# Edge payloads scattered from 128 partitions instead of 125 in a two-layer graph kernel

## The chip, the cores and the metric

One core of a Trainium2 chip runs the whole kernel. The metric is the device time of one execution in microseconds; of the kernel before it is 2751.93 us (median of 3 runs, 2751.85 to 2754.9).

## What is computed

A graph of N = 3125 nodes (256 features each) and E = 53125 edges, sorted by `dst`, passes through two layers. Each layer adds a graph convolution and a mixing layer to the nodes, and then a mixture of eight experts, two for each node. The part that matters here is the first layer's edge attention, and the sums over edges of the second:

```python
e = exp(leaky_relu(el[src] + er[dst]))          # per edge and head
w = e / max(segment_sum(e, src), eps)[src]
heads = [segment_sum(w[:, h] * x[dst], src) for h in range(4)]
# second layer: per edge, summed at the same src
time = segment_sum(relu(edge_attr @ W_time.T + b_time), src)
```

Every edge carries 32 attribute values. All sums go by `src`, while the edges come sorted by `dst`, so the kernel first sorts the edges by the tile of nodes that their `src` lies in.

## The kernel before, in words

The 3125 nodes are T = 25 tiles of P = 125. The kernel runs in stages with a barrier between them: the front stage, edge aggregation, the finish of the graph attention, the first experts, the second layer's keys and values and its update, the second experts, and the combination.

The change lies in the front stage (`front`, tiles named `A_...`). The edges lie on 125 partitions with EC = 425 on each. SP loads `src` and `dst` (L375, L376), writes empty payloads to the array `slots` in DRAM (L381, eight stores), loads the nodes and the weights, and then the attributes of each round of EU = 25 edge columns into one of two buffers of `pay` (L403). It issues all of these in this order from one queue. A round's attribute load waits until the scatters of two rounds earlier, from the same buffer, have landed.

DVE turns `src` into a tile number (L450 to L462), compares it with all 25 tile numbers (L167), runs a scan over the result (L171) and reduces per tile (`bins_vector`). Two matmuls (`bins_tensor`) add up over the partitions. From this come a position for each edge and its row in `slots`, first for 50 columns and then for the others (L201, L205, L211 to L216); then a map from slot tiles to node tiles (L222, L225). Only after that does DVE normalise the nodes, and with PE and ACT build the attention table and run the first layer's mixing and its MLP (up to L538). All of that is independent of the scatters.

POOL makes constants, waits for the first 50 columns' row numbers and for the filled slots, and then runs 17 rounds. In each it copies the edges' ends and row numbers to the round's buffers (L435, L436), waits for the attributes, and issues 25 indirect DMAs (L441). Each writes one edge column: one payload row of 34 values (136 bytes) from each partition to a row of `slots` given by `ids`. Rounds from the third on also wait for all row numbers (`s_rows`). At the end POOL waits until all scatters have landed, and the stage's barrier follows.

The edge stage (`edge_aggregation`, tiles `D_...`) then reads `slots` in order, four slot tiles of 128 at a time (L757), and POOL gathers the table rows of each edge's `dst` (L777, 128 rows in each indirect DMA). The experts' gathers and scatters are L1322 and L1330, of 128 rows each too.

```python
for u in range(EU):
    gp.indirect_dma_start(g["slots"], bass.IndirectOffsetOnAxis(ap=ids[:, b, u:u + 1], axis=0),
                          pay[:, b, u, :], None).then_inc(s_scat[b], 16)
```

Of the kernel before, what the change touches and what calls it, by code (L numbers as in the profile page):

```python
# [41 lines left out]
H1 = 682  # L42
H1C = 6
EPS = 1e-5
assert T * P == N and EC * P == E and EC % (2 * EU) == EU and ET % 4 == 0
assert (E + T * (SLOT - 1)) // SLOT <= ET and (N * TOPK + NE * (SLOT - 1)) // SLOT == FT
EVEN = P // 16 * 16
SPANS = ((0, EVEN), (EVEN, P))
# [102 lines left out]


def bins_buffers(st, B, C, room=0):
    onehot = st.sb("onehot", [P, max(B * C, room)])
    return dict(
        onehot_flat=onehot, onehot=onehot[:, 0:B * C].rearrange("p (b c) -> p b c", b=B), cum=st.sb("cum", [P, B, C]), cnt=st.sb("cnt", [P, B + 1]),
        part=st.sb("part", [P, B]), tot=st.sb("tot", [P, B]), toti=st.sb("toti", [P, B], I32),
        pad=st.sb("pad", [P, B]), start=st.sb("start", [P, B + 1]), posf=st.sb("posf", [P, C]),
        done=st.sem("bin_done"), counted=st.sem("bin_counted"), summed=st.sem("bin_summed"))


def bins_vector(v, k, bin_of, number, one, B, C, psum, parts, rows, map_out, map_n, tile_at, two, wide, ready):
# [1 line left out]


    oh, cum, cnt, done = k["onehot"], k["cum"], k["cnt"], k["done"]
    v.tensor_tensor(oh[:, :, :], bin_of.unsqueeze(1).broadcast_to([P, B, C]),  # L167
                    number[0:P, 0:B].unsqueeze(2).broadcast_to([P, B, C]), ALU.is_equal).then_inc(done, 1)
    v.wait_ge(done, 1)

    v.tensor_tensor_scan(cum[:, :, :].rearrange("p b c -> p (b c)"), one[0:P, 0:1].broadcast_to([P, B * C]),  # L171
                         oh[:, :, :].rearrange("p b c -> p (b c)"), 0.0, ALU.mult, ALU.add).then_inc(done, 1)
    v.memset(cnt[:, 0:1], 0.0).then_inc(done, 1)
    v.wait_ge(done, 3)
# [2 lines left out]
    v.tensor_tensor(k["part"][:, :], cnt[:, 1:B + 1], cnt[:, 0:B], ALU.subtract).then_inc(k["counted"], 1)  # L177

    v.wait_ge(k["summed"], 1)
    v.tensor_scalar(k["toti"][:, :], psum[0:P, B:2 * B], float(SLOT - 1), None, ALU.add).then_inc(done, 1)  # L180
    v.wait_ge(done, 5)
    v.tensor_scalar(k["toti"][:, :], k["toti"][:, :], 7, 7, ALU.logical_shift_right,
                    ALU.logical_shift_left).then_inc(done, 1)
# [1 line left out]
    v.tensor_copy(k["pad"][:, :], k["toti"][:, :]).then_inc(done, 1)  # L185
    v.memset(k["start"][:, 0:1], 0.0).then_inc(done, 1)
    v.wait_ge(done, 8)
    v.tensor_tensor_scan(k["start"][:, 1:B + 1], one[0:P, 0:1].broadcast_to([P, B]), k["pad"][:, :], 0.0,
                         ALU.mult, ALU.add).then_inc(done, 1)
    v.wait_ge(done, 9)  # L190

    v.tensor_tensor(k["tot"][:, :], psum[0:P, 0:B], k["start"][:, 0:B], ALU.add).then_inc(done, 1)
    v.wait_ge(done, 10)
    v.scalar_tensor_tensor(out=k["tot"][:, :], in0=k["tot"][:, :], scalar=-1.0, in1=cnt[:, 0:B],
                           op0=ALU.add, op1=ALU.subtract).then_inc(done, 1)
# [1 line left out]
    n = 11  # L197
# [33 lines left out]
def bins_tensor(pe, k, before, ones, B, psum):  # L231

    pe.wait_ge(k["counted"], 1)
    pe.matmul(psum[0:P, 0:B], before[0:P, 0:P], k["part"][:, :], start=True, stop=True)
    pe.matmul(psum[0:P, B:2 * B], ones[0:P, 0:P], k["part"][:, :], start=True, stop=True).then_inc(k["summed"], 1)


def tile_of(x, t):
# [54 lines left out]
def front(nc, a, g):  # L293
# [3 lines left out]

    bank = g["bank"]
    table_rows = g["table"].rearrange("(t p) f -> t p f", p=P)
    attr = a["edge_attr_32"].rearrange("(p c) f -> p c f", c=EC)  # L300
    slots_pf = g["slots"].rearrange("(p t) f -> p (t f)", p=SLOT)
    FILLS = 8
    ROUNDS = EC // EU
    MC = MLP // 128
    with Stage(nc, "A") as st:
        src_i = st.sb("src_i", [P, EC], I32)
        dst_i = st.sb("dst_i", [P, EC], I32)
        src_f = st.sb("src_f", [P, EC])
        own = st.sb("own_tile", [P, EC])
        ends = st.sb("ends", [P, EC, 2], I32)  # L310
        k = bins_buffers(st, T, EC, ET * (T - 1))
        pos_i = st.sb("pos_i", [P, EC], I32)
        lane_i = st.sb("lane_i", [P, EC], I32)
        tile_i = st.sb("tile_i", [P, EC], I32)
        row_i = st.sb("row_i", [P, EC], I32)
        narrow = st.sb("narrow", [1, ET])
        fill = st.sb("fill", [128, ET // FILLS, PAY])
        pay = st.sb("pay", [P, 2, EU, PAY])
        ids = st.sb("ids", [P, 2, EU], I32)
        w72 = st.sb("w72", [128, KC, TAB + NH])  # L320
        wT = st.sb("wT", [HD, D])
        wlrT = st.sb("wlrT", [HD, 2 * NH])
# [18 lines left out]
        c0 = st.sb("c0", [128, KC, D])  # L341
        c0_row = st.sb("c0_row", [1, D])

        x1 = k["cum"][:, :, :].rearrange("p b c -> p (b c)")[:, 0:T * D].rearrange("p (t f) -> p t f", f=D)
        mv1 = st.sb("mv1", [P, T, 2])
        rstd1 = st.sb("rstd1", [P, T])
        lnT = st.sb("lnT", [128, 2, KC])
# [2 lines left out]
        fc2 = st.sb("fc2", [128, MC, D])  # L350
        fb2 = st.sb("fb2", [1, D])
        gT = st.sb("gT", [128, 2, MC, P])
        s_edges, s_w, s_x, s_wm = st.sem("edges"), st.sem("weights"), st.sem("x_loaded"), st.sem("mix_weights")
        s_const, s_ones = st.sem("const"), st.sem("ones")
        s_fill, s_filled = st.sem("fill"), st.sem("filled")
        s_rows, s_ends = st.sem("rows_ready"), st.sem("round_ends")
        s_go, s_own = st.sem("round_go"), st.sem("own_row")
        s_attr, s_scat = st.sems("attr_loaded"), st.sems("scattered")
# [13 lines left out]

        @block.sync
        def _(sp):
            sp.dma_start(src_i[:, :], a["src"].rearrange("(p c) -> p c", c=EC)).then_inc(s_edges, 16)  # L375
            sp.dma_start(dst_i[:, :], a["dst"].rearrange("(p c) -> p c", c=EC)).then_inc(s_edges, 16)  # L376

            sp.wait_ge(s_fill, 3)
            w = ET // FILLS * PAY
            for q in range(FILLS):  # L380
                sp.dma_start(slots_pf[:, q * w:(q + 1) * w],  # L381
                             fill[:, :, :].rearrange("p t f -> p (t f)")).then_inc(s_filled, 16)
            sp.dma_start(g["x"][:, :, :], a["x"].rearrange("(t p) f -> p t f", p=P)).then_inc(s_x, 16)
# [14 lines left out]
            for dst, src in mix:
                sp.dma_start(dst, src).then_inc(s_wm, 16)

            def load(n, r, b):
                wait_count(sp, s_scat[b], r * (16 * EU))
                sp.dma_start(pay[:, b, :, 0:AT], attr[:, bass.ds(n * EU, EU), :]).then_inc(s_attr[b], 16)  # L403
            over_rounds(sp, load, ROUNDS // 2, 2, ROUNDS % 2)

        @block.gpsimd
        def _(gp):
# [22 lines left out]
            def scatter(n, r, b):  # L430
                if not isinstance(r, int):
                    gp.wait_ge(s_rows, 2)

                wait_count(gp, s_scat[b], r * (16 * EU))
                gp.tensor_copy(pay[:, b, :, AT:PAY].bitcast(I32), ends[:, bass.ds(n * EU, EU), :]).then_inc(s_ends, 1)  # L435
                gp.tensor_copy(ids[:, b, :], row_i[:, bass.ds(n * EU, EU)]).then_inc(s_ends, 1)  # L436
                gp.wait_ge(s_ends, n * 2 + 2)
                gp.wait_ge(s_attr[b], r * 16 + 16)
                gp.sem_inc(s_go, 1)
                for u in range(EU):  # L440
                    gp.indirect_dma_start(g["slots"], bass.IndirectOffsetOnAxis(ap=ids[:, b, u:u + 1], axis=0),  # L441
                                          pay[:, b, u, :], None).then_inc(s_scat[b], 16)
            over_rounds(gp, scatter, ROUNDS // 2, 2, ROUNDS % 2)
            gp.wait_ge(s_scat[0], (ROUNDS // 2 + 1) * 16 * EU)
# [268 lines left out]
def edge_aggregation(nc, a, g, w_in):  # L713
# [1362 lines left out]
```

## Time and profile before

| what | value |
|---|---|
| median of 3 runs | 2751.93 us |
| the profiled execution | 2757.35 us |
| its span, first to last instruction | 2755.6 us |
| mean granted TensorE clock, share of full speed | 0.867 |
| PE matmul busy | 2072.6 us (75%) |
| DVE busy | 1073.9 us (39%) |
| ACT busy | 660.9 us (24%) |
| POOL busy | 1328.0 us (48%), 1253 instructions |

The shares are means over the span, and the stages differ: which engine sets the length of one is read from the stage's own windows and timeline. An indirect DMA issued by POOL shows as a busy instruction of POOL; the movement of the data itself isn't in that time. Where a row ends in "issue", the engine waited for nothing that the profile shows.

### The profile page before, as it was taken

Reading aid. Unit: us, or ns where it says so; the run is one execution under the profiler, and the core shown is the slowest. Engines: PE = TensorE matmul, PEld = TensorE weight load, DVE = VectorE, ACT = ScalarE, POOL = GpSimd, SP = SyncE. Lnnn points to the kernel's source line nnn. Section 1 sums busy time; section 2 is a strip of 40 time slices with the busy share of each in tenths; the row PEclk is TensorE's granted clock in tenths of the full one; section 3 lists DMA queues with packets and bytes.
Section 4 is the critical chain, followed back from the end, with each engine's and each line's share of the span. In section 5 each row is a group of like instructions: output and inputs, shape, how many; then the busy total and the mean of one; then the engine's idle time right before and its main releaser. Section 6 shows DMA issues by size and latency. Waiting matters only on the chain. (4 is left out here: it accounts for less than half of the span.)

```text
span 2755.6 us, 37141 instructions
## 1 busy us (share of the span) xinstructions
PE 2072.6 (75%) x10427; PEld 1575.3 (57%) x10428; DVE 1073.9 (39%) x2122; ACT 660.9 (24%) x2059; POOL 1328.0 (48%) x1253
## 2 busy tenths in 40 slices
PE   0277688500199999999548999994999789999991
PEld 0153377400176666666447999994456667777771
DVE  8711311000176666666764222221765521111113
ACT  0020133200022222222321333331544112222220
POOL 0877777777677777777601333332312012222220
PEclk9985599855599999999857999997999589999996
DMA  6121111111222222222332111112600400011015
GB/s 209 22 33 20 21 24 23 23 19 23 54 47 53 47 53 54 46 53 46 15 113 91 34 38 34 38 34 77 210 21 0 128 23 30 30 33 32 30 29 145
DMA packets 166961, 141.73 MB, mean 51 GB/s; under 512 B 87112, under 2 KB 142517, under 8 KB 166787
## 3 DMA queue, kind: packets, MB, share of 16 engines
q1 hardware_dynamic: 121963, 84.69, 11.0%
q0 software_dynamic: 38432, 52.44, 9.6%
q10 hardware_dynamic: 6520, 4.05, 0.5%
q8 instruction: 21, 0.34, 0.1%
q14 instruction: 25, 0.20, 0.0%
HBM read 100.61 MB, written 40.01 MB: 51 GB/s over the span
## 5 line engine op out<-in xcount | busy, mean ns | idle before, releaser
L441 POOL DMA_INDIRECT slots<-A_pay,A_ids x425 | 517.2, 1217 | 153.2 <-issue 144.6
L777 POOL DMA_INDIRECT D_hg<-table,D_pay x440 | 468.8, 1066 | 139.5 <-issue 133.5
L1330 POOL DMA_INDIRECT ys<-E_y,M_place x112 | 126.9, 1133 | 613.3 <-DVE E_y L1530 355.4
L861 PE MATMUL bank<-D_val,D_hot 128*125 128x325 f32 x880 | 282.0, 444 | 2.1 <-DVE D_val L812 2.1
L1486 PE MATMUL bank<-W_w_in,E_xT 128*128 x896 | 269.1, 453 | 0.1
L822 DVE TENSOR_TENSOR G_agg<-G_agg,bank 125x325 f32 x440 | 215.9, 491 | 53.4 <-DVE G_agg L822 20.5
L1376 PEld LDWEIGHTS bank<-E_xT,E_w 128*128 128x128 f32 x1792 | 211.3, 194 | 2.8
L1486 PEld LDWEIGHTS bank<-W_w_in,E_xT 128*128 128x128 f32 x896 | 166.8, 191 | 78.1 <-issue 2.6
L1376 PE MATMUL bank<-E_xT,E_w 128*128 128x128 f32 x1792 | 211.4, 277 | 0.0
L1322 POOL DMA_INDIRECT E_xt<-xn_rows,M_token x112 | 123.2, 1100 | 181.3 <-SPq L107 145.3
L1389 PE MATMUL bank<-M_w_out,E_hT 128*128 x896 | 202.8, 380 | 0.8 <-DVE E_y L1411 0.8
L868 PE MATMUL bank<-ident,D_attr 128*128 128x128 f32 x110 | 30.4, 276 | 220.3 <-ACT D_attr L916 220.3
L861 PEld LDWEIGHTS bank<-D_val,D_hot 128*125 128x125 f32 x880 | 159.4, 191 | 48.6 <-DVE D_val L812 2.6
L1522 DVE TENSOR_TENSOR E_h<-E_h,bank 128x341 f32<-128x341 f32 x112 | 52.1, 507 | 345.5 <-ACT E_h L1544 345.5
L1429 ACT ACTIVATE E_hT<-bank,M_b 128x128 f32<-128x128 f32 x448 | 121.6, 383 | 267.1 <-PE bank L1376 267.1
L1389 PEld LDWEIGHTS bank<-M_w_out,E_hT 128*128 128x128 f32 x896 | 166.1, 190 | 21.3 <-issue 1.2
L1505 PE MATMUL bank<-M_w_out,E_hT 128*128 (+1 forms) x672 | 165.2, 388 | 1.2 <-ACT E_hT L1552 1.2
L868 PEld LDWEIGHTS bank<-ident,D_attr 128*128 128x128 f32 x110 | 15.5, 141 | 233.1 <-ACT D_attr L916 222.2
L1505 PEld LDWEIGHTS bank<-M_w_out,E_hT 128*128 128x128 f32 (+1 forms) x672 | 122.9, 189 | 42.2 <-issue 20.0
L812 DVE TENSOR_TENSOR D_val<-D_hg,D_val 128x1024 f32<-128x1024 f32 x110 | 134.3, 1221 | 1.5 <-ACT D_val L919 1.5
L1411 DVE TENSOR_TENSOR E_y<-bank,M_b 128x256 f32<-128x256 f32 x56 | 23.8, 425 | 274.6 <-PE bank L1389 274.6
L879 PEld LDWEIGHTS bank<-el,D_hotT 125*128 125x128 f32 x880 | 109.4, 195 | 33.8 <-issue 33.7
(329 smaller groups left out, 3198.6 us busy)
## 6 DMA issues: line engine op xcount, KB each, us to landing
W_w_in<-in_L_ffn_w_T SPq DMA_DIRECT2D x32, 341.0 KB
W_w_in<-in_L_ffn_W_T SPq DMA_DIRECT2D x16, 512.0 KB
M_w_out<-in_L_ffn_W_T SPq DMA_DIRECT2D x8, 1024.0 KB
slots<-A_fill SPq DMA_DIRECT2D x8, 935.0 KB, 11.5
D_pay<-slots SPq DMA_DIRECT2D x110, 68.0 KB, 1.9
D_hg<-table,D_pay POOLq DMA_INDIRECT x440
slots<-A_pay,A_ids POOLq DMA_INDIRECT x425
A_pay<-in_edge_attr SPq DMA_DIRECT2D x17, 390.6 KB
```

The costliest lines, as they stand in the source:

```text
L441: gp.indirect_dma_start(g["slots"], bass.IndirectOffsetOnAxis(ap=ids[:, b, u:u + 1], axis=0), pay[:, b, u, :], None).then_inc(s_scat[b], 16)
L777: gp.indirect_dma_start(hg[:, b, j, :], None, g["table"], bass.IndirectOffsetOnAxis(ap=pay[:, b, j, AT + 1:PAY].bitcast(I32), axis=0)).the ...
L812: v.tensor_tensor(val[:, p, :, 0:O_W].rearrange("p j (h f) -> p j h f", h=NH), hg[:, b, :, 0:HD].unsqueeze(2).broadcast_to([128, G, NH, HD ...
L822: v.tensor_tensor(tile_of(agg, window[j]), tile_of(agg, window[j]), bank[4 + j][0:P, 0:VW], ALU.add).then_inc(s_agg, 1)
L861: pe.matmul(bank[4 + j][0:P, 0:VW], hot[:, b % VR, j, :], val[:, b % VR, j, :], start=True, stop=True).then_inc(s_main, 1)
L1322: gp.indirect_dma_start(xt[:, t % 2, :], None, g["xn"], bass.IndirectOffsetOnAxis(ap=token[:, t:t + 1], axis=0)).then_inc(s_x[t % 2], 16)
L1330: gp.indirect_dma_start(g["ys"], bass.IndirectOffsetOnAxis(ap=place[:, t:t + 1], axis=0), y[:, t % 2, :], None).then_inc(s_st[t % 2], 16)
L1376: mm = pe.matmul(hb[b][m // 4][:, m % 4 * 128:(m % 4 + 1) * 128], w1[:, b, c, m * 128:(m + 1) * 128], xT[:, b, c, :], start=c == 0, stop=c ...
L1389: mm = pe.matmul(yb[:, 0:D], hT[:, b, n, :], w_out["t"][:, bass.ds(e, 1), n, :].rearrange("p o f -> p (o f)"), start=n == 0, stop=n == HC - 1)
L1429: o = act.activation(hT[:, b, n, :], hb[b][n // 4][:, n % 4 * 128:(n % 4 + 1) * 128], ACT.Relu, bias=tile_of(w_out["b1"], e)[:, n:n + 1])
L1486: mm = pe.matmul(HB[n][:, 0:half], xT[:, b, c, :], w_in["t"][:, bass.ds(e * KC + c, 1), n * half:(n + 1) * half].rearrange("p o f -> p (o ...
L1505: mm = pe.matmul(yb[:, 0:D], hT[0:w, b, n, :], w_out["t"][0:w, bass.ds(e, 1), n, :].rearrange("p o f -> p (o f)"), start=n == 0, stop=n == ...
```

## The change

The edges are laid out on EP = 128 partitions. EM = 415 columns are full (53120 edges); the ER = 5 edges that are left form one more column, 415, on partitions 0 to 4. A round still takes 25 columns; the last round takes 15 full columns and the one of 5, so there are 416 scatters: 415 of 128 rows and one of 5. `src` and `dst` are loaded in two parts each. The last column is first set on DVE (`src` to N, `dst` to 0), so that the lanes without an edge fall in no tile; SP waits for that (`s_none`) before it issues the two small loads, and DVE starts when all four have landed. The arrays and operations of `bins_vector` and `bins_tensor` go over 128 partitions and 416 columns. Outside the front stage nothing changes.

```diff
-EC = E // P
+EP = 128
+EM = E // EP
+ER = E - EM * EP
+EC = EM + 1
...
-    attr = a["edge_attr_32"].rearrange("(p c) f -> p c f", c=EC)
+    attr = a["edge_attr_32"][0:EP * EM, :].rearrange("(p c) f -> p c f", c=EM)
+    attr_rest = a["edge_attr_32"][EP * EM:E, :]
...
-    ROUNDS = EC // EU
+    ROUNDS = EM // EU + 1
+    LAST = EM - (ROUNDS - 1) * EU
...
-            sp.dma_start(src_i[:, :], a["src"].rearrange("(p c) -> p c", c=EC)).then_inc(s_edges, 16)
-            sp.dma_start(dst_i[:, :], a["dst"].rearrange("(p c) -> p c", c=EC)).then_inc(s_edges, 16)
+            for ends_of, name in ((src_i, "src"), (dst_i, "dst")):
+                sp.dma_start(ends_of[:, 0:EM], a[name][0:EP * EM].rearrange("(p c) -> p c", c=EM)).then_inc(s_edges, 16)
+            sp.wait_ge(s_none, 2)
+            for ends_of, name in ((src_i, "src"), (dst_i, "dst")):
+                sp.dma_start(ends_of[0:ER, EM:EC], a[name][EP * EM:E].unsqueeze(1)).then_inc(s_edges, 16)
...
-                sp.dma_start(pay[:, b, :, 0:AT], attr[:, bass.ds(n * EU, EU), :]).then_inc(s_attr[b], 16)
+                if isinstance(n, int) and n == ROUNDS - 1:
+                    sp.dma_start(pay[:, b, 0:LAST, 0:AT], attr[:, n * EU:EM, :]).then_inc(s_attr[b], 16)
+                    sp.dma_start(pay[0:ER, b, LAST, 0:AT], attr_rest).then_inc(s_attr[b], 16)
+                else:
+                    sp.dma_start(pay[:, b, :, 0:AT], attr[:, bass.ds(n * EU, EU), :]).then_inc(s_attr[b], 16)
...
-                for u in range(EU):
-                    gp.indirect_dma_start(g["slots"], bass.IndirectOffsetOnAxis(ap=ids[:, b, u:u + 1], axis=0),
-                                          pay[:, b, u, :], None).then_inc(s_scat[b], 16)
+                for u in range(w):
+                    lanes = ER if ending and u == LAST else EP
+                    gp.indirect_dma_start(g["slots"], bass.IndirectOffsetOnAxis(ap=ids[0:lanes, b, u:u + 1], axis=0),
+                                          pay[0:lanes, b, u, :], None).then_inc(s_scat[b], 16)
...
         def _(v):
-            v.wait_ge(s_edges, 32)
+            v.memset(src_i[:, EM:EC], N).then_inc(s_none, 1)
+            v.memset(dst_i[:, EM:EC], 0).then_inc(s_none, 1)
+            v.wait_ge(s_edges, 64)
```

## Rows read from the trace of the kernel before

**Rows 1.** A window in which POOL works alone; columns as the heading row names them.
```profile
core 0: us, PE busy (x) PEld busy (x) DVE busy (x) ACT busy (x) POOL busy (x), PEclk, DMA share, GB/s
600.00:700.00 100.00, 0.00 (x0) 0.00 (x0) 0.00 (x0) 0.00 (x0) 78.14 (x72) 0.50 0.17 20
```

**Rows 2.** POOL's groups: busy us, mean ns, then idle us before them and its releasers.
```profile
L441 POOL DMA_INDIRECT slots<-A_pay,A_ids x425 | 517.2, 1217 | 153.2 <-issue 144.6 <-POOL A_ids L436 8.7
```

**Rows 3.** POOL's timeline: start us, duration us, instruction, idle before it.
```profile
68.08 1.39 POOL L441 DMA_INDIRECT slots<-A_pay,A_ids  x1 [13.11 <-issue]
...
71.26 1.18 POOL L441 DMA_INDIRECT slots<-A_pay,A_ids  x1 [0.30 <-issue]
...
86.32 11.86 POOL L441 DMA_INDIRECT slots<-A_pay,A_ids  x1 [0.30 <-issue]
...
116.05 0.24 POOL L435 COPY A_pay<-A_ends 125x50 int32<-125x50 int32 x1
117.38 1.25 POOL L441 DMA_INDIRECT slots<-A_pay,A_ids  x1 [0.96 <-POOL A_ids L436]
...
730.28 1.19 POOL L441 DMA_INDIRECT slots<-A_pay,A_ids  x1 [0.30 <-issue]
736.23 0.24 POOL L769 IOTA D_row_no<- 128x125 f32 x1 [4.76 <-POOLq L111]
...
744.74 0.94 POOL L777 DMA_INDIRECT D_hg<-table,D_pay  x1 [0.30 <-issue]
```

**Rows 4.** DVE's timeline in the front stage.
```profile
7.21 0.38 DVE L450 CAST A_src_f<-A_src_i 125x425 f32<-125x425 int32 x1 [7.07 <-DMA A_dst_i<-in_dst]
9.76 11.23 DVE L167 TENSOR_TENSOR A_onehot<-A_own_tile,bin_no 125x10625 f32<-125x10625 f32 x1
21.02 22.30 DVE L171 TENSOR_TENSOR_SCAN A_cum<-ones,A_onehot 125x10625 f32<-125x10625 f32 x1
54.30 13.09 DVE L201 SCALAR_TENSOR_TENSOR A_cum<-A_cum,A_tot,A_onehot 125x375 f32<-125x375 f32 x25 [0.15 <-DVE A_row_i L216]
85.96 11.15 DVE L222 TENSOR_TENSOR A_onehot<-tile_at,A_start 1x10560 f32<-1x10560 f32 x1 [0.15 <-DVE A_row_i L216]
526.01 0.42 DVE L538 TENSOR_TENSOR x_nodes<-x_nodes,bank 125x256 f32<-125x256 f32 x1 [2.65 <-PE bank L641]
```

**Rows 5.** The four lines with indirect DMAs: duration ns min/median/max, first and last start us.
```profile
L441 POOL DMA_INDIRECT slots<-A_pay,A_ids x425: 1182/1187/11859, 68.1 to 730.3; - x142
L777 POOL DMA_INDIRECT D_hg<-table,D_pay x440: 940/944/1941, 742.2 to 1343.8; - x147
L1322 POOL DMA_INDIRECT E_xt<-xn_rows,M_token x112: 944/970/1562, 1476.9 to 2671.4; - x112
L1330 POOL DMA_INDIRECT ys<-E_y,M_place x112: 969/987/2006, 1496.8 to 2700.1; - x112
```

**Rows 6.** SP's DMA issues, in order of time.
```profile
0.82 0.39 SPq L375 DMA_DIRECT2D A_src_i<-in_src  x1
1.27 0.28 SPq L376 DMA_DIRECT2D A_dst_i<-in_dst  x1
2.66 8.31 SPq L381 DMA_DIRECT2D slots<-A_fill  x8
...
11.97 34.64 SPq L384 DMA_DIRECT2D A_w<-in_L_gnn_W  x1
...
54.27 11.35 SPq L403 DMA_DIRECT2D A_pay<-in_edge_attr  x2
```

**Rows 7.** Windows of the fills, of the load of x_nodes, of the first payload.
```profile
16.00:18.00 2.00, 0.00 (x0) 0.00 (x0) 2.00 (x1) 0.00 (x0) 0.00 (x0) 1.00 1.01 419
30.00:40.00 10.00, 0.00 (x0) 0.00 (x0) 10.00 (x1) 0.00 (x0) 0.00 (x0) 1.00 0.34 121
62.00:64.00 2.00, 0.00 (x0) 0.00 (x0) 2.00 (x5) 0.00 (x0) 0.00 (x0) 1.00 0.43 68
```

**Rows 8.** The page's DMA issues: size of one, median us to landing.
```profile
D_pay<-slots SPq DMA_DIRECT2D x110, 68.0 KB, 1.9
```

More of the change, by code:

```diff
@@ L44 @@
 EPS = 1e-5
-assert T * P == N and EC * P == E and EC % (2 * EU) == EU and ET % 4 == 0
+assert T * P == N and 0 < ER < EP and EM // EU == 16 and ET % 4 == 0
 assert (E + T * (SLOT - 1)) // SLOT <= ET and (N * TOPK + NE * (SLOT - 1)) // SLOT == FT
@@ L153, in bins_buffers @@
 def bins_buffers(st, B, C, room=0):
-    onehot = st.sb("onehot", [P, max(B * C, room)])
+    onehot = st.sb("onehot", [EP, max(B * C, room)])
     return dict(
-        onehot_flat=onehot, onehot=onehot[:, 0:B * C].rearrange("p (b c) -> p b c", b=B), cum=st.sb("cum", [P, B, C]), cnt=st.sb("cnt", [P, B + 1]),
-        part=st.sb("part", [P, B]), tot=st.sb("tot", [P, B]), toti=st.sb("toti", [P, B], I32),
-        pad=st.sb("pad", [P, B]), start=st.sb("start", [P, B + 1]), posf=st.sb("posf", [P, C]),
+        onehot_flat=onehot, onehot=onehot[:, 0:B * C].rearrange("p (b c) -> p b c", b=B), cum=st.sb("cum", [EP, B, C]), cnt=st.sb("cnt", [EP, B + 1]),
+        part=st.sb("part", [EP, B]), tot=st.sb("tot", [EP, B]), toti=st.sb("toti", [EP, B], I32),
+        pad=st.sb("pad", [EP, B]), start=st.sb("start", [EP, B + 1]), posf=st.sb("posf", [EP, C]),
         done=st.sem("bin_done"), counted=st.sem("bin_counted"), summed=st.sem("bin_summed"))
@@ L166, in bins_vector @@
     oh, cum, cnt, done = k["onehot"], k["cum"], k["cnt"], k["done"]
-    v.tensor_tensor(oh[:, :, :], bin_of.unsqueeze(1).broadcast_to([P, B, C]),
-                    number[0:P, 0:B].unsqueeze(2).broadcast_to([P, B, C]), ALU.is_equal).then_inc(done, 1)
+    v.tensor_tensor(oh[:, :, :], bin_of.unsqueeze(1).broadcast_to([EP, B, C]),
+                    number[0:EP, 0:B].unsqueeze(2).broadcast_to([EP, B, C]), ALU.is_equal).then_inc(done, 1)
     v.wait_ge(done, 1)
-    v.tensor_tensor_scan(cum[:, :, :].rearrange("p b c -> p (b c)"), one[0:P, 0:1].broadcast_to([P, B * C]),
+    v.tensor_tensor_scan(cum[:, :, :].rearrange("p b c -> p (b c)"), one[0:EP, 0:1].broadcast_to([EP, B * C]),
                          oh[:, :, :].rearrange("p b c -> p (b c)"), 0.0, ALU.mult, ALU.add).then_inc(done, 1)
@@ L179, in bins_vector @@
     v.wait_ge(k["summed"], 1)
-    v.tensor_scalar(k["toti"][:, :], psum[0:P, B:2 * B], float(SLOT - 1), None, ALU.add).then_inc(done, 1)
+    v.tensor_scalar(k["toti"][:, :], psum[0:EP, B:2 * B], float(SLOT - 1), None, ALU.add).then_inc(done, 1)
     v.wait_ge(done, 5)
@@ L187, in bins_vector @@
     v.wait_ge(done, 8)
-    v.tensor_tensor_scan(k["start"][:, 1:B + 1], one[0:P, 0:1].broadcast_to([P, B]), k["pad"][:, :], 0.0,
+    v.tensor_tensor_scan(k["start"][:, 1:B + 1], one[0:EP, 0:1].broadcast_to([EP, B]), k["pad"][:, :], 0.0,
                          ALU.mult, ALU.add).then_inc(done, 1)
     v.wait_ge(done, 9)
-    v.tensor_tensor(k["tot"][:, :], psum[0:P, 0:B], k["start"][:, 0:B], ALU.add).then_inc(done, 1)
+    v.tensor_tensor(k["tot"][:, :], psum[0:EP, 0:B], k["start"][:, 0:B], ALU.add).then_inc(done, 1)
     v.wait_ge(done, 10)
@@ L233, in bins_tensor @@
     pe.wait_ge(k["counted"], 1)
-    pe.matmul(psum[0:P, 0:B], before[0:P, 0:P], k["part"][:, :], start=True, stop=True)
-    pe.matmul(psum[0:P, B:2 * B], ones[0:P, 0:P], k["part"][:, :], start=True, stop=True).then_inc(k["summed"], 1)
+    pe.matmul(psum[0:EP, 0:B], before[0:EP, 0:EP], k["part"][:, :], start=True, stop=True)
+    pe.matmul(psum[0:EP, B:2 * B], ones[0:EP, 0:EP], k["part"][:, :], start=True, stop=True).then_inc(k["summed"], 1)
 def tile_of(x, t):
@@ L299, in front @@
     table_rows = g["table"].rearrange("(t p) f -> t p f", p=P)
-    attr = a["edge_attr_32"].rearrange("(p c) f -> p c f", c=EC)
+    attr = a["edge_attr_32"][0:EP * EM, :].rearrange("(p c) f -> p c f", c=EM)
+    attr_rest = a["edge_attr_32"][EP * EM:E, :]
     slots_pf = g["slots"].rearrange("(p t) f -> p (t f)", p=SLOT)
     FILLS = 8
-    ROUNDS = EC // EU
+    ROUNDS = EM // EU + 1
+    LAST = EM - (ROUNDS - 1) * EU
     MC = MLP // 128
     with Stage(nc, "A") as st:
[L306 to L310, printed above, removed]
+        src_i = st.sb("src_i", [EP, EC], I32)
+        dst_i = st.sb("dst_i", [EP, EC], I32)
+        src_f = st.sb("src_f", [EP, EC])
+        own = st.sb("own_tile", [EP, EC])
+        ends = st.sb("ends", [EP, EC, 2], I32)
         k = bins_buffers(st, T, EC, ET * (T - 1))
[L312 to L315, printed above, removed]
+        pos_i = st.sb("pos_i", [EP, EC], I32)
+        lane_i = st.sb("lane_i", [EP, EC], I32)
+        tile_i = st.sb("tile_i", [EP, EC], I32)
+        row_i = st.sb("row_i", [EP, EC], I32)
         narrow = st.sb("narrow", [1, ET])
         fill = st.sb("fill", [128, ET // FILLS, PAY])
-        pay = st.sb("pay", [P, 2, EU, PAY])
-        ids = st.sb("ids", [P, 2, EU], I32)
+        pay = st.sb("pay", [EP, 2, EU, PAY])
+        ids = st.sb("ids", [EP, 2, EU], I32)
         w72 = st.sb("w72", [128, KC, TAB + NH])
@@ L342, in front @@
         c0_row = st.sb("c0_row", [1, D])
-        x1 = k["cum"][:, :, :].rearrange("p b c -> p (b c)")[:, 0:T * D].rearrange("p (t f) -> p t f", f=D)
+        x1 = k["cum"][0:P, :, :].rearrange("p b c -> p (b c)")[:, 0:T * D].rearrange("p (t f) -> p t f", f=D)
         mv1 = st.sb("mv1", [P, T, 2])
@@ L352, in front @@
         gT = st.sb("gT", [128, 2, MC, P])
-        s_edges, s_w, s_x, s_wm = st.sem("edges"), st.sem("weights"), st.sem("x_loaded"), st.sem("mix_weights")
+        s_none, s_edges, s_w, s_x, s_wm = st.sem("no_edges"), st.sem("edges"), st.sem("weights"), st.sem("x_loaded"), st.sem("mix_weights")
         s_const, s_ones = st.sem("const"), st.sem("ones")
@@ L434, in scatter @@
                 wait_count(gp, s_scat[b], r * (16 * EU))
[L435 to L436 removed]
+                ending = isinstance(n, int) and n == ROUNDS - 1
+                w = LAST + 1 if ending else EU
+                gp.tensor_copy(pay[:, b, 0:w, AT:PAY].bitcast(I32), ends[:, bass.ds(n * EU, w), :]).then_inc(s_ends, 1)
+                gp.tensor_copy(ids[:, b, 0:w], row_i[:, bass.ds(n * EU, w)]).then_inc(s_ends, 1)
                 gp.wait_ge(s_ends, n * 2 + 2)
[L438 removed]
+                gp.wait_ge(s_attr[b], r * 16 + (32 if ending else 16))
                 gp.sem_inc(s_go, 1)
[L440 to L442 removed]
+                for u in range(w):
+                    lanes = ER if ending and u == LAST else EP
+                    gp.indirect_dma_start(g["slots"], bass.IndirectOffsetOnAxis(ap=ids[0:lanes, b, u:u + 1], axis=0),
+                                          pay[0:lanes, b, u, :], None).then_inc(s_scat[b], 16)
             over_rounds(gp, scatter, ROUNDS // 2, 2, ROUNDS % 2)
[L444 removed]
+            gp.wait_ge(s_scat[0], ROUNDS // 2 * 16 * EU + 16 * (LAST + 1))
             gp.wait_ge(s_scat[1], ROUNDS // 2 * 16 * EU)
```

## The prediction, made before the result was known
> **What bounds the kernel now.** I first read the page's slices: around a quarter of the time PE stands still while POOL works on at an even share. The windows show it bare: from 600 to 700 us PE, DVE and ACT run nothing, while POOL issues scatters [rows 1]. The chain of waits covers only the very end of the span and says nothing of this stretch, so I went on to POOL's groups and its timeline. The group of L441 holds 517.2 us busy and 153.2 us idle in 425 scatters [rows 2]. The first starts at 68.08, the last at 730.28 and lasts 1.19, and POOL's next work, in the edge stage, is at 736.23 [rows 3]. So the chain runs from 68.08 to 731.47, 663.4 us. DVE's last instruction of the front stage ends at 526.43 [rows 4], over 200 us earlier: the scatters alone set the end of that stage, and all later work starts behind it.
>
> **What one scatter costs.** Two scatters follow each other in 1.18 us plus a gap of 0.30 [rows 3]. One is odd: it starts at 86.32 and lasts 11.86, beside L222 on DVE, which runs from 85.96 to 97.11 [rows 3, 4]. I take that as a stall of 11.86 - 1.19 = 10.67 us. Without it L441's busy time is 506.5 us, 1.192 each; the rest of the chain, 663.4 - 517.2 = 146.2 us, is 0.344 for each scatter, and holds the 0.30 gaps and the copies of a round (116.05 to 117.38 where a plain gap would be 0.30).
>
> **The scatters of the change.** 16 rounds of 25 and one of 16 make 416, nine fewer. At the old price that is 9 x 1.536 = 13.8 us. But each now takes 128 lanes, and the trace has no scatter of 136-byte rows from 128 lanes. Its other three indirect transfers all have 128 lanes: the gather L777 of 272-byte rows has a median of 944 ns, the gather L1322 of 1 KB rows 970, the scatter L1330 of 1 KB rows 987, and L441 with its 125 lanes and the shortest rows 1187 [rows 5]. Per lane that is 7.4 to 7.7 ns against 9.5. Neither row length (longest where it is cheaper) nor direction (17 ns between L1330 and L1322) explains the surplus; the lane count that isn't a whole number of sixteens is what sets L441 apart. Bounds: 944 below; above, 1187 x 128 / 125 = 1215, if the price goes by lanes. I take 944 + 17 = 960, by the row nearest in row length plus the difference of the directions. With the 5 ns that L441's mean lies above its median the scatters cost 416 x 0.965 = 401.4 us. The gap of L777 is the same 0.30 as L441's [rows 3], so the rest stays at 416 x 0.344 = 143.1. L222 is untouched, so the stall stays: 10.7. Together 555.2 us in place of 663.4. Each further ns on a scatter is 0.42 us. The last scatter has 5 lanes; its price can't be off by more than one scatter, about 1 us.
>
> **The start of the chain.** The first scatter needs row numbers from DVE, filled slots and its payload. DVE begins at 7.21, when both edge lists have landed [rows 4], issued at 0.82 and 1.27 [rows 6]. A 125-partition load goes at 121 GB/s with a DMA share of 0.34, about five engines of the 16 (x_nodes, the stretch 30 to 40), a 128-partition store at 419 with 1.01 (the fills) [rows 7]. If the edge lists, 415 KB, go from the one rate to the other, 3.4 us become 1.0, and DVE begins 2.4 earlier. Against this stand SP's wait for two column memsets, which DVE can run at once as it has nothing before 7.21, and two loads of 5 words, on which DVE's new wait (for 64) now ends. SP issues them behind the lists, in about 0.3 each, before the fills, which it starts at 2.66 once POOL's memsets are done, so no queue behind it is late. A load lands 1.9 after its issue (D_pay) [rows 8]: 1.55 + 0.6 + 1.9 = 4.05, within the 4.8 that is left. Were the price 2 us higher, it would eat this gain and no more. The bins run over 10400 columns in place of 10625: 11.23 + 22.30 us less 2.1% is 0.7 [rows 4]; the two matmuls and small operations don't change. So row numbers come 3.1 earlier, and L201's second part, 13.09 us over 375 columns, now 366, ends at about 67.39 - 3.1 - 0.3 = 64.0.
>
> The payload load is issued at 54.27 [rows 6], behind x_nodes, whose drain holds SP from 11.97 to 46.61 and which the change leaves at 125 partitions. So its issue doesn't move. Its 391 KB flow at 68 GB/s in the stretch 62 to 64 [rows 7], 5.7 us; on 16 engines in place of five at most 218 GB/s, 1.9 us. That gives 68.08 - 3.8 = 64.3. Both reckonings end near 64, so I take 64.2, 3.9 less, between 0 (another cause holds it) and 8 (it lands as soon as the weights ahead of it have). The later payload loads have a round, 25 x 1.3 us, to land in, and the extra load of the last round with its wait for 32 has the same cover; if that failed, it would cost its 1.9 us once.
>
> **The sum.** The chain ends at 64.2 + 555.2 = 619.4, not 731.5: 112 us less. DVE's other front work ends at 526, and so stays 93 us ahead of it. What follows is unchanged: the edges keep their order within a partition and across partitions, so slots, gathers and the edge stage are the same but for five edges. The profiled execution took 2757.35 us (span 2755.6); it becomes 2645. The median is 5.4 below the profiled one, so 2751.9 - 112.1 = 2640 us.
>
> **The rivals.**
> *The price goes by lanes or stays with the short row.* L441's surplus belongs to 136-byte rows; a scatter costs 1.187 to 1.215. Then 416 x (1.192 to 1.220) + 143.1 + 10.7 = 650 to 661 us, the chain ends at 714 to 725, and the time is 2734 to 2746. For it: no row has this shape. Against it: 1 KB rows cost less than 136-byte ones. A page speaks for it: the Trainium skill, Perfetto Trace Analysis, section "DMA Instruction — SWDGE (GPSIMD)", says that what a profile shows of such an instruction ends when the last descriptor has been generated. The edges, and so the descriptors, stay 53,125; a price by descriptors gives 1.215 us and 2746. The trace agrees in part only, since its prices per lane are 7.4 and 9.5 ns.
> *Half of it.* A scatter costs about 1.07 because the surplus is shared by lanes and row length: 2640 + 110 x 0.42 = 2686. Only the lack of a row speaks for it.
> *More DMA engines per scatter, and slower.* If POOL pays for each DMA engine that a scatter uses, going from five to sixteen raises the price. If all 243 ns of L441 above L777 were five engines' price, 49 each, sixteen would cost 0.944 + 0.78 = 1.72 us, the chain 416 x 2.07 + 10.7 = 872, and the time 2751.9 - 3.9 + 872 - 663.4 = 2957. It decides from (663.4 + 3.9 - 10.7) / 416 - 0.344 = 1.234 us a scatter on. Against it: the three 128-lane rows are cheaper. The Trainium skill, DMA: Bandwidth & Descriptors, section "Why a DMA increments its semaphore by 16 and not by 1", has a transfer use the largest count up to 16 that divides its partitions, five for 125 and sixteen for 128; the loads agree (share 0.34 and 1.01), and no row here shows it for a scatter.
>
> **How the numbers follow.** The low price: 0.80; by lanes or row: 0.11; half: 0.05; slower by engines: 0.02; the remaining 0.02 for a chain ended by something the trace doesn't show. Within the likeliest case 944 to 987 is -7 to +11 us, the start 4 either way, so 2625 to 2657. For 8 in 10 I go down to 2622 and up to 2694, through the case of half; by lanes or row stays outside. A measurement of this kernel tells 0.2%, 5.5 us, from no change: faster 0.95 (all but a price at the top of the lanes case, the slower rival and the rest), within 0.2% 0.02, slower 0.03.
>
> **What would show it.** L441's group: 416 instructions, median 0.94 to 0.99. First scatter near 64, DVE's first cast near 4.8, POOL's first edge-stage instruction near 624. One scatter of about 11.6 us beside L222. The edge stage no shorter or longer than before. A median near 1.2 refutes the main step; a shorter chain with an unmoved edge stage would mean that it didn't set the end.

## The result and the profile after

The changed kernel takes 2635.15 us (median of 4 runs, 2628.17 to 2637.55) beside 2753.41 us of the kernel before, a ratio of 0.9563 with a 95% interval of 0.954 to 0.9586. That is 118 us less; 112 were forecast, and a time of 2640 us. The profiled execution took 2636.38 us, its span 2634.7.

First the groups with indirect DMAs on the page, the counterpart of [rows 2]:

```profile
L794 POOL DMA_INDIRECT D_hg<-table,D_pay x440 | 470.4, 1069 | 139.4 <-issue 133.5
L456 POOL DMA_INDIRECT slots<-A_pay,A_ids x416 | 411.9, 990 | 146.1 <-issue 121.7
```

From the views of the two lines, the durations in ns (min/median/max) with first and last start, for [rows 5]:

```profile
L456 POOL DMA_INDIRECT slots<-A_pay,A_ids x416: 867/958/11544, 61.8 to 614.4; - x139
L794 POOL DMA_INDIRECT D_hg<-table,D_pay x440: 940/944/1969, 624.6 to 1227.9; - x147
```

POOL's timeline around the chain's start, its stall and its end, for [rows 3]:

```profile
61.77 2.69 POOL L456 DMA_INDIRECT slots<-A_pay,A_ids  x1 [10.54 <-DMA A_pay<-in_edge_attr]
64.77 0.95 POOL L456 DMA_INDIRECT slots<-A_pay,A_ids  x1 [0.30 <-issue]
66.03 0.96 POOL L456 DMA_INDIRECT slots<-A_pay,A_ids  x1 [0.31 <-issue]
...
81.18 11.54 POOL L456 DMA_INDIRECT slots<-A_pay,A_ids  x1 [0.30 <-issue]
93.03 0.96 POOL L456 DMA_INDIRECT slots<-A_pay,A_ids  x1 [0.30 <-issue]
...
613.10 0.96 POOL L456 DMA_INDIRECT slots<-A_pay,A_ids  x1 [0.30 <-issue]
614.36 0.87 POOL L456 DMA_INDIRECT slots<-A_pay,A_ids  x1 [0.30 <-issue]
618.74 0.24 POOL L786 IOTA D_row_no<- 128x125 f32 x1 [3.51 <-POOLq L114]
```

A scatter of 128 lanes now takes 0.96 us where one of 125 took 1.19, with the same gap of 0.30; the last one, of 5 lanes, takes 0.87. The edge stage begins at 618.74 in place of 736.23, 117.5 us earlier. The remaining 3.4 of the span's 120.9 us lie behind the front stage. The gather L794, which sets much of the edge stage's work on POOL, has kept its median of 944 ns.

DVE's timeline, for [rows 4], and SP's issues, for [rows 6]:

```profile
4.21 0.52 DVE L467 CAST A_src_f<-A_src_i 128x416 f32<-128x416 int32 x1 [3.22 <-DMA A_dst_i<-in_dst]
6.86 10.99 DVE L170 TENSOR_TENSOR A_onehot<-A_own_tile,bin_no 128x10400 f32<-128x10400 f32 x1
50.57 12.85 DVE L204 SCALAR_TENSOR_TENSOR A_cum<-A_cum,A_tot,A_onehot 128x366 f32<-128x366 f32 x25 [0.15 <-DVE A_row_i L219]
63.45 15.44 DVE L208 TENSOR_REDUCE A_posf<-A_cum 128x366 f32<-128x9150 f32 x1
80.75 11.15 DVE L225 TENSOR_TENSOR A_onehot<-tile_at,A_start 1x10560 f32<-1x10560 f32 x1 [0.15 <-DVE A_row_i L219]
521.31 0.42 DVE L555 TENSOR_TENSOR x_nodes<-x_nodes,bank 125x256 f32<-125x256 f32 x1 [2.65 <-PE bank L658]
```

```profile
12.21 32.33 SPq L392 DMA_DIRECT2D A_w<-in_L_gnn_W  x1
...
52.96 6.59 SPq L415 DMA_DIRECT2D A_pay<-in_edge_attr  x2
```

DVE begins 3.0 us earlier and its last front work ends at 521.7, still 93 us ahead of POOL's last scatter. The first scatter lasts 2.69 us and ends at 64.46, one microsecond behind L204's last operation (63.42); the stall beside L225 ends at 92.72, 0.8 behind L225. In between, 11 scatters run and a twelfth begins beside the reduction L208, which lasts 15.44 us, and none of them is held. These three facts are what the later experiments take up.

### The profile page after: what moved, and what is told of

Its sections match the earlier page's. It is cut to its first block and busy times, and to the rows that moved or that the text cites. A ratio compares the mean times of both kernels' runs of the same rounds, so it can differ in the third digit from the quotient of the medians.

```text
span 2634.7 us, 37137 instructions
## 1 busy us (share of the span) xinstructions
PE 2069.7 (79%) x10427; PEld 1573.7 (60%) x10428; DVE 1071.1 (41%) x2124; ACT 660.7 (25%) x2059; POOL 1223.6 (46%) x1244
## 5 line engine op out<-in xcount | busy, mean ns | idle before, releaser
L794 POOL DMA_INDIRECT D_hg<-table,D_pay x440 | 470.4, 1069 | 139.4 <-issue 133.5
L456 POOL DMA_INDIRECT slots<-A_pay,A_ids x416 | 411.9, 990 | 146.1 <-issue 121.7
L896 PE MATMUL bank<-el,D_hotT 125*128 x880 | 110.4, 249 | 1.6 <-ACT D_hotT L939 1.6
```

The lines of the kernel that those rows point to most:

```text
L794: gp.indirect_dma_start(hg[:, b, j, :], None, g["table"], bass.IndirectOffsetOnAxis(ap=pay[:, b, j, AT + 1:PAY].bitcast(I32), axis=0)).the ...
L896: mm = pe.matmul(bank[3][:, j * NH:(j + 1) * NH], hotT[:, b % 2, j, :], tile_of(g["el"], window[j]), start=True, stop=True)
```

## The experiments

All are edits of the changed kernel. The line numbers of the scatter are L456 to L466, by kernel.

**125 of the 128 lanes.** The layout, the loads and the count of scatters stay; the payloads of three partitions are left out.

```diff
-                    lanes = ER if ending and u == LAST else EP
+                    lanes = ER if ending and u == LAST else 125
```

> The changed kernel, but each full scatter sends 125 of its 128 lanes (the payloads of three partitions are left out). Same 416 scatters, same layout, same loads. Theory A (a lane count that isn't a whole number of sixteens makes POOL's scatter dear): its median goes from 0.958 back to about 1.187 us, the front stage grows by 415 x 0.229 = 95 us, POOL's first edge-stage instruction is at about 714, and the time is about 2730 us. Theory B (the gain came with the layout of 128 partitions or with POOL's price for a lane): the median is 0.958 x 125 / 128 = 0.936 or stays at 0.958, and the time is 2626 to 2636 us.

```profile
L456 POOL DMA_INDIRECT slots<-A_pay,A_ids x416: 871/1187/11546, 61.8 to 711.7; - x139
```

```profile
716.10 0.24 POOL L786 IOTA D_row_no<- 128x125 f32 x1 [3.57 <-POOLq L114]
```

The median is 1187 ns again, to the nanosecond that of [rows 5], and the edge stage begins at 716.10. The time is 2737.04 us, a ratio of 0.9926 (0.9903 to 0.9949). So 97.4 of the 117.5 us come from the lane count of a scatter, and 20.1 from everything else. Of these, nine scatters at the old price are 13.8, the earlier start is 4.8 by the second scatter (64.99 here), and the time between the last scatter and the next stage is 1.2 shorter, 4.76 before and 3.57 here. The second scatter of the kernel before:

```profile
69.78 1.18 POOL L441 DMA_INDIRECT slots<-A_pay,A_ids  x1 [0.31 <-issue]
```

Theory B is out: neither the layout alone nor a price for each lane makes the scatter cheap.

**A ladder of lane counts.** Each round scatters 25 columns with these numbers of lanes, and leaves the other payloads out.

```diff
+LADDER = [128, 128, 127, 127, 126, 126, 125, 125, 124, 124, 122, 120, 120, 116, 113, 112, 112, 104, 96, 96, 80, 64, 64, 48, 16]
...
-                    lanes = ER if ending and u == LAST else EP
+                    lanes = ER if ending and u == LAST else LADDER[u]
```

> The changed kernel, but the 25 scatters of a round send 128, 128, 127, 127, 126, 126, 125, 125, 124, 124, 122, 120, 120, 116, 113, 112, 112, 104, 96, 96, 80, 64, 64, 48 and 16 lanes, in this order (the other payloads are left out). Theory A1 (anything but a whole number of sixteens pays a surplus of about 0.23 us): 127 to 113 and 104 lanes take 1.1 to 1.2 us, while 128, 112, 96, 80, 64, 48 and 16 lie on a falling line from 0.958. Theory A2 (the price goes by the number of DMA engines, the largest divisor of the lane count up to sixteen): 120 lanes (fifteen engines) and 126 (fourteen) are nearly as cheap as 128, while 127 (one), 122 (two) and 124 (four) are as dear as 125 (five) or dearer. Theory B (by lanes alone): all lie on one line through 0.958 at 128, 0.936 at 125 and 0.84 at 112.

One round on POOL's timeline, in the order of the list; the rows shown have 128, 127, 126, 125, 124, 122, 120, 116, 113, 112, 80 and 16 lanes:

```profile
308.38 0.98 POOL L457 DMA_INDIRECT slots<-A_pay,A_ids  x1 [0.30 <-issue]
309.66 2.55 POOL L457 DMA_INDIRECT slots<-A_pay,A_ids  x1 [0.30 <-issue]
...
315.37 0.97 POOL L457 DMA_INDIRECT slots<-A_pay,A_ids  x1 [0.30 <-issue]
...
317.94 1.18 POOL L457 DMA_INDIRECT slots<-A_pay,A_ids  x1 [0.30 <-issue]
...
320.90 1.32 POOL L457 DMA_INDIRECT slots<-A_pay,A_ids  x1 [0.30 <-issue]
...
324.15 1.66 POOL L457 DMA_INDIRECT slots<-A_pay,A_ids  x1 [0.30 <-issue]
326.11 1.00 POOL L457 DMA_INDIRECT slots<-A_pay,A_ids  x1 [0.30 <-issue]
...
328.70 1.27 POOL L457 DMA_INDIRECT slots<-A_pay,A_ids  x1 [0.30 <-issue]
330.28 2.36 POOL L457 DMA_INDIRECT slots<-A_pay,A_ids  x1 [0.30 <-issue]
332.94 0.94 POOL L457 DMA_INDIRECT slots<-A_pay,A_ids  x1 [0.30 <-issue]
...
339.17 0.90 POOL L457 DMA_INDIRECT slots<-A_pay,A_ids  x1 [0.30 <-issue]
...
343.97 0.85 POOL L457 DMA_INDIRECT slots<-A_pay,A_ids  x1 [0.30 <-issue]
```

The 127 lanes are the dearest and 126 cost no more than 128. A surplus for a broken sixteen (A1) is refuted by 126 and 120, and a price by lanes (B) by 127. What fits is A2 with a price: divide the lanes by their largest divisor up to sixteen, and a scatter takes about 0.85 us and 13.4 ns for each row of that share. 127 and 113 have no such divisor but one: 0.85 + 127 x 0.0134 = 2.55 and 0.85 + 113 x 0.0134 = 2.36. For 122, 61 rows: 1.67; for 125, 25 rows: 1.19; for 128, 8 rows: 0.96; for 16 lanes, one row: 0.86. The worst of the list is 124 (31 rows: 1.27 by the formula, 1.32 measured). The 0.85 and 13.4 are fitted to these rows, for scatters of 136 bytes a lane. The place in the list doesn't make the price: two scatters of one count in a row differ by 0.02 us at most, and 125 lanes cost here what they cost in the run above (1.18 and 1.187). The Trainium skill, DMA: Bandwidth & Descriptors, section "Why a DMA increments its semaphore by 16 and not by 1", says that a DMA uses the largest number of engines, up to 16, that divides the slowest dimension of both its access patterns; the prices agree with that division. That engines are what is counted isn't seen here, only the price.

**The edge lists on 125 partitions and 3.** Only the loads of `src` and `dst` go back to the old width.

```diff
-                sp.dma_start(ends_of[:, 0:EM], a[name][0:EP * EM].rearrange("(p c) -> p c", c=EM)).then_inc(s_edges, 16)
+                for lo, hi in ((0, 125), (125, EP)):
+                    sp.dma_start(ends_of[lo:hi, 0:EM], a[name][lo * EM:hi * EM].rearrange("(p c) -> p c", c=EM)).then_inc(s_edges, 16)
...
-            v.wait_ge(s_edges, 64)
+            v.wait_ge(s_edges, 96)
```

> The changed kernel with each edge list's main load cut in two, 125 partitions and 3, so that the larger part goes on as few DMA engines as before. DVE's first cast moves from 4.21 back to about 7.2, and the end of L204's second part from 63.42 to about 66.4. Theory C (a DVE stretch of operations with two inputs keeps POOL's first scatter from ending): the first scatter still starts near 61.8 but lasts to about 67.4, 5.6 us in place of 2.69, and the stage ends 3 us later, near 621.7, and the time grows by 3 us over the changed kernel. Theory D (the payload load alone sets the start): the second scatter stays near 64.8 and the stage's end at 618.7.

POOL's timeline, then DVE's and SP's:

```profile
64.06 3.79 POOL L457 DMA_INDIRECT slots<-A_pay,A_ids  x1 [9.45 <-DMA A_pay<-in_edge_attr]
68.15 0.96 POOL L457 DMA_INDIRECT slots<-A_pay,A_ids  x1 [0.30 <-issue]
...
623.09 0.24 POOL L787 IOTA D_row_no<- 128x125 f32 x1 [3.58 <-POOLq L114]
```

```profile
53.95 12.85 DVE L204 SCALAR_TENSOR_TENSOR A_cum<-A_cum,A_tot,A_onehot 128x366 f32<-128x366 f32 x25 [0.15 <-DVE A_row_i L219]
```

```profile
11.95 34.80 SPq L393 DMA_DIRECT2D A_w<-in_L_gnn_W  x1
...
54.56 7.23 SPq L416 DMA_DIRECT2D A_pay<-in_edge_attr  x2
```

DVE's first cast is at 7.72, and L204 ends at 66.80. The first scatter ends at 67.85, again 1.05 behind it, and the second starts at 68.15, 3.4 later than in the changed kernel: theory C. The first one's start isn't where it was (64.06 in place of 61.77), since SP is held for 34.80 us behind the nodes' load in place of 32.33 and issues the payload at 54.56 in place of 52.96. So the wide load of the edge lists also brought the payload's issue forward. The stage ends 4.35 us later, and the time of the one run is 2645.69 us; beyond the 4.35 the trace of one run can't say which part of that is due to the edit.

**The payload on 125 partitions and 3.**

```diff
-                    sp.dma_start(pay[:, b, :, 0:AT], attr[:, bass.ds(n * EU, EU), :]).then_inc(s_attr[b], 16)
+                    for lo, hi in ((0, 125), (125, EP)):
+                        sp.dma_start(pay[lo:hi, b, :, 0:AT], attr[lo:hi, bass.ds(n * EU, EU), :]).then_inc(s_attr[b], 16)
...
-                gp.wait_ge(s_attr[b], r * 16 + (32 if ending else 16))
+                gp.wait_ge(s_attr[b], r * 32 + 32)
```

> The changed kernel with each full round's payload load cut in two, 125 partitions and 3. The first payload then flows at about 68 GB/s again. Theory D (the payload load sets the start): the first scatter moves from 61.77 to 65 or 66 and then takes a plain 0.96, so the second starts 2 us later than in the changed kernel, and the stage ends 2 us later, near 620.7. Theory C (DVE sets it): the second scatter stays within 0.5 us of 64.8. The later rounds: the load has 31 us, so neither theory expects a wait in them.

```profile
65.60 1.18 POOL L457 DMA_INDIRECT slots<-A_pay,A_ids  x1 [14.36 <-DMA A_pay<-in_edge_attr]
67.08 0.96 POOL L457 DMA_INDIRECT slots<-A_pay,A_ids  x1 [0.31 <-issue]
```

Now the payload is late, behind L204's end, and the first scatter is short (1.18). The second starts 2.3 us later than in the changed kernel, as theory D has it. Both theories hold, each where its part is the later one: in the changed kernel the payload allows a start at 61.77, and DVE's stretch holds the scatter until 64.46. The stage ends 3.8 us later (the one run took 2647.42 us), of which 1.5 lie behind the second scatter; there the median of a scatter is 962 ns here, and in the run above too, and 958 in the changed kernel. I have no cause for these 4 ns.

**The payload first.** The first two payload loads are issued ahead of the nodes and the weights.

```diff
...
+            load(0, 0, 0)
+            load(1, 0, 1)
             sp.dma_start(g["x"][:, :, :], a["x"].rearrange("(t p) f -> p t f", p=P)).then_inc(s_x, 16)
...
-            over_rounds(sp, load, ROUNDS // 2, 2, ROUNDS % 2)
+            with sp.Fori(1, ROUNDS // 2) as r:
+                for b in range(2):
+                    load(r * 2 + b, r, b)
+            load(ROUNDS - 1, ROUNDS // 2, 0)
```

> The changed kernel with the payload loads of the first two rounds issued ahead of the load of the nodes and of the weights. They then land long before 50 us, and POOL is ready at about 51.2, when its copies end. Theory C (DVE's 25 operations with two inputs, L204's second part, hold POOL as one stretch): the first scatter starts near 51.5 but ends only about 1 us after L204, near 64.5, the second starts at 64.8 as in the changed kernel, and the stage's end stays at 618.7 within 1 us. Theory E (POOL gets in between two of those operations): several scatters are issued before 63.4, each dearer than 0.96, and the stage ends 3 to 10 us earlier.

```profile
52.24 1.51 POOL L461 DMA_INDIRECT slots<-A_pay,A_ids  x1 [1.00 <-POOL A_ids L455]
54.05 10.20 POOL L461 DMA_INDIRECT slots<-A_pay,A_ids  x1 [0.30 <-issue]
64.55 0.96 POOL L461 DMA_INDIRECT slots<-A_pay,A_ids  x1 [0.30 <-issue]
```

POOL is ready 9.5 us earlier and gains 1.3 of it at the stage's end (617.25, against 618.53 of the changed kernel in the same set, runs taken together on one chip; the one run took 2636.59 us): one scatter gets through between two of L204's operations, the next is held for 10.20 us until they end. C is nearly right, and E for one scatter. In the last set below two got through (a third was held for 8.89), so it isn't fixed how many do.

**The map by 24 one-input comparisons.**

```diff
-    v.tensor_tensor(wide, tile_at[0:1, 0:map_n].unsqueeze(2).broadcast_to([1, map_n, B - 1]),
-                    k["start"][0:1, 1:B].unsqueeze(1).broadcast_to([1, map_n, B - 1]), ALU.is_ge).then_inc(done, 1)
+    for b in range(1, B):
+        o = v.tensor_scalar(wide[:, :, b - 1], tile_at[0:1, 0:map_n], k["start"][0:1, b:b + 1], None, ALU.is_ge)
+    o.then_inc(done, 1)
```

> The changed kernel with L225, one comparison of 10560 elements with two inputs on one partition, replaced by 24 comparisons of 440 elements, each with one input and a scalar. Theory F (the long two-input operation is what holds the scatter of 11.54 us): that scatter takes about 0.96, some others beside the short operations up to 0.4 more, so the stage ends 8 to 10.6 us earlier, at 608 to 611, and the time is 2625 to 2628 us, 0.953 of before. Rival G (any long busy stretch of DVE holds POOL, or 24 operations in a row do as one did): a scatter of 8 to 12 us stays beside them and the time stays at 2635.

POOL's timeline, then DVE's:

```profile
81.19 13.03 POOL L457 DMA_INDIRECT slots<-A_pay,A_ids  x1 [0.30 <-issue]
94.52 0.95 POOL L457 DMA_INDIRECT slots<-A_pay,A_ids  x1 [0.30 <-issue]
```

```profile
80.76 13.34 DVE L226 TENSOR_SCALAR A_onehot<-tile_at,A_start 1x440 f32<-1x440 f32 x24 [0.16 <-DVE A_row_i L219]
94.13 11.14 DVE L229 TENSOR_REDUCE A_narrow<-A_onehot 1x440 f32<-1x10560 f32 x1
```

F is refuted as I put it. The 24 operations have one tensor input each and hold POOL as long as they last, 13.03 us, 1.5 longer than L225 did. The stage ends at 620.61, 2.1 us later than the changed kernel's in the same set, and the time is 2638.94 us, ratio 0.9581 (0.9564 to 0.9598): no gain. The reduction behind them, 11.14 us, holds nothing. Both edits together:

> The changed kernel with both edits: the first two payload loads ahead of the nodes, and the map's comparison in 24 single-input operations. By theories C and F: the gain of the second edit alone, 2625 to 2628 us, nothing from the first. By theories E and F: 2615 to 2625 us. By G: 2635 or, with E, 2625 to 2632.

It took 2632.81 us, ratio 0.9568 (0.9553 to 0.9582): what the one edit loses at the stage's end the other nearly gives back, and the stage ends at 618.60. The changed kernel in the same set:

> The changed kernel once more, unedited, beside the other three on one chip, so that their differences of a few us can be read. Front stage as before: a first scatter of about 2.7 us, a median of 0.96, POOL's first edge-stage instruction near 618.7; ratio to the kernel before 0.954 to 0.959.

2634.55 us, 0.9563 (0.955 to 0.9576), the stage's end at 618.53.

**The map on TensorE.** A second input isn't needed for the hold, so the map is now made with a DVE operation that is short.

```diff
-    v.tensor_tensor(wide, tile_at[0:1, 0:map_n].unsqueeze(2).broadcast_to([1, map_n, B - 1]),
-                    k["start"][0:1, 1:B].unsqueeze(1).broadcast_to([1, map_n, B - 1]), ALU.is_ge).then_inc(done, 1)
+    v.wait_ge(k["mapped"], 1)
+    v.tensor_copy(k["col"][:, :], wide[1]).then_inc(done, 1)
     v.wait_ge(done, n + 1)
-    v.tensor_reduce(two, wide, AXX, ALU.add).then_inc(done, 1)
+    v.tensor_scalar(k["onehot_flat"][0:B, 0:map_n], tile_at[0:B, 0:map_n], k["col"][:, 0:1], None, ALU.is_ge).then_inc(k["past"], 1)
+    v.wait_ge(k["mapped"], 2)
+    v.tensor_scalar(map_out, wide[0], -1.0, None, ALU.add).then_inc(done, 1)
...
+    pe.matmul(counts[1], k["start"][0:1, 0:B], ones[0:1, 0:1], start=True, stop=True).then_inc(k["mapped"], 1)
+    pe.wait_ge(k["past"], 1)
+    pe.matmul(counts[0], ones[0:B, 0:1], k["onehot_flat"][0:B, 0:ET], start=True, stop=True).then_inc(k["mapped"], 1)
```

> The changed kernel with the tile map made otherwise: the bins' starts are turned onto 25 partitions by a matmul, one DVE comparison of 25 x 440 elements (about 0.5 us) replaces L225, a matmul with ones adds up over the bins and replaces L228, and one copy from PSUM writes the map. Theory H (a scatter is held for as long as DVE's element-by-element operation lasts, whichever its inputs): the scatter of 11.55 us becomes one of 1.0 to 1.7, the stage ends about 10.4 us earlier, at 608, and the time is 2624 us, 0.9525 of before. Rival G2 (the hold comes from somewhere else in this stretch, or moves to another operation): a scatter of 8 us or more stays, and the ratio stays at 0.956.

POOL's timeline at the place of the stall, and the stage's end; then DVE's comparison:

```profile
79.90 0.95 POOL L461 DMA_INDIRECT slots<-A_pay,A_ids  x1 [0.30 <-issue]
81.16 1.02 POOL L461 DMA_INDIRECT slots<-A_pay,A_ids  x1 [0.30 <-issue]
82.48 0.95 POOL L461 DMA_INDIRECT slots<-A_pay,A_ids  x1 [0.30 <-issue]
...
608.07 0.24 POOL L791 IOTA D_row_no<- 128x125 f32 x1 [3.51 <-POOLq L114]
```

```profile
80.91 0.44 DVE L229 TENSOR_SCALAR A_onehot<-tile_at,A_col 25x440 f32<-25x440 f32 x1
```

The stall is gone (1.02), and the stage ends 10.5 us earlier: theory H. The time is 2624.96 us, ratio 0.9546 (0.9532 to 0.956). With the payload loads first as well:

> The same, with the payload loads of the first two rounds issued ahead of the nodes, which ended the stage 1.3 us earlier. By theory H: stage's end near 607, time 2622 to 2624 us, ratio 0.952. By G2: 0.956.

2623.41 us, 0.9534 (0.9521 to 0.9548), stage's end 606.82. The changed kernel was not in this set, and the interval of the first of the two (0.9532 to 0.956) overlaps its interval above (0.955 to 0.9576). The last set has the second of them and the changed kernel side by side:

> The changed kernel, unedited, as the measure for the next run on the same chip: ratio 0.955 to 0.958 to the kernel before, stage's end near 618.5.

> The kernel with the map on TensorE and the first payload loads ahead of the nodes once more, beside the changed kernel. If the 11.7 us by which its front stage is shorter in the trace reach the end, its ratio lies 0.0043 under the changed kernel's, near 0.952; if they are given back later, the two ratios agree.

The changed kernel took 2636.76 us, 0.9566 (0.9553 to 0.9579), the other 2626.63 us, 0.9522 (0.9509 to 0.9536). The intervals don't meet: 10.1 us less by the medians and about 12 by the ratios, where the traces of this set have the stage end 13.2 earlier (605.44 against 618.62). This version beats both kernels.

## Why the prediction was right, and which of its steps were not

**The scatters set the front stage's end.** As forecast: the end of the stage moved by 117.5 us, and DVE's last front work ends at 521.7. The edge stage that follows kept its gather's price.

**The price of a 128-lane scatter.** Forecast 0.960, median 0.958. The size came from the nearest 128-lane rows and held; the reason given for it did not. With 136-byte rows at 0.958 us, the rivals that tied the surplus to the short row, wholly or by half, are out. I read the surplus of [rows 5] as the mark of a lane count that isn't a whole number of sixteens. The ladder shows 126 and 120 lanes as cheap as 128, and 127 lanes at 2.55 us. What counts is the share that is left after the division by the largest divisor up to sixteen. For 128 both rules give the same price, so the time couldn't tell them apart, and that a wrong reason led to the right price was luck. By mine, 126 partitions would have been wrongly ruled out; 127 would have been put at about 1.2 us.

**The slower rival had the sign of its rule reversed.** It charged POOL for each engine that a transfer uses. The ladder shows the contrary: 127 lanes, undivided, are the dearest. The division by five for 125 and sixteen for 128, which it cited, is the one that fits the prices.

**The chain.** Forecast 555.2 us, measured 615.23 - 61.77 = 553.5. The busy part was forecast as 401.4 + 10.7 = 412.1 and is 411.9; the rest was 143.1 and is 141.6. The agreement of the busy part to 0.2 us is luck in part: the 414 scatters that nothing held took 0.9606 us in the mean where 0.965 was put, 1.8 us less in all, and the hold of the first scatter, 1.7 us, stood in no term of the sum. The stall beside the map's comparison came as said, 11.54 us.

**The start.** The step that the payload's issue doesn't move failed: it moved from 54.27 to 52.96, and the run with narrow edge lists shows it at 54.56, so the wide lists did it. The load's own gain was put too low as well: the first scatter started 13.8 us behind this issue before and 8.8 after, 5.0 less where 3.8 were forecast. DVE came 3.0 us earlier (2.4 forecast). The two reckonings that ended near 64 were two limits, not one: the payload allowed 61.77, while DVE's 25 operations kept the first scatter until 64.46. With the forecast start of 64.2 the second scatter would have come at 65.5; it came at 64.77. The chain ended at 615.23, 4.2 us ahead of the forecast 619.4.

**The end.** POOL's first work of the edge stage was forecast near 624 and came at 618.74. From the last scatter to the next stage 4.76 us became 3.51, which the sum left unchanged. The run with 125 lanes has 3.57, so it isn't the price of 128 lanes; the last scatter of 5 lanes is common to both, but no run changed it alone, and the cause stays open.

**Behind the front stage** 3.4 us were gained that no step forecast. In the traces a wait of DVE for the output weights' load in the second layer's keys (26.0 us before, 22.6 after) has this size. It is 25.0 and 24.0 in two other executions of the same changed kernel, so it varies without the change. I don't count it as a gain.

**The range.** The terms named for the likeliest case, -7 to +11 us and 4 for the start, add up to 2629 to 2655 us around 2640, and not to 2625 to 2657 as the prediction has it; 2635.15 lies in both.

## What to carry to other kernels

Price an indirect DMA by the lanes of one instruction divided by their largest divisor up to sixteen, not by the rows in total (the runs show it for scatters of 136-byte rows): going from 125 lanes to 128 saved 0.23 us for each of 416 scatters, seven times what the nine instructions fewer saved. When a queue of GpSimd (POOL in the rows) sets the end of a stage, look at each long DVE operation beside it and at the one scatter that lasts as long; making that operation short, not merely splitting it, ended the stage another 10 us earlier. A change of layout moves more than the transfer that it is made for: here the wider list loads brought forward a payload load that is issued behind them on the same queue.

## What the runs showed of the hardware that I had not expected

A scatter of 127 lanes takes 2.55 us of GpSimd's time and one of 126 takes 0.97. A DVE comparison, with two inputs or with one and a scalar, holds GpSimd's scatter to its end (11.54 and 13.03 us), and so do 25 operations in a row (10.20), though one or two scatters can slip in at their beginning. Reductions of 15.44 and 11.14 us hold none, and neither do 25 batch-norm statistics in a row (L133, 8.26 us in the run with the map on TensorE). Two inputs aren't what tells these kinds apart, since 24 operations with one input held; what does isn't settled by the runs.
